# A causal convolution of four taps: first tap by ScalarE, the other three by VectorE as product plus sum in place

## Chip, cores and metric

One core of a Trainium2 chip runs the whole kernel in one launch. The metric is the device time in microseconds, as the median of several runs. The time of the kernel before is 1345.97 us (three runs, 1341.33 to 1346.51).

## What is computed

A perceiver block over four batches. The latents `x` (4, 256, 256) attend with 16 heads of 16 to a context of 4096 rows; the result is added to `x`, normalised, and goes through a Mamba mixer, then through a feed-forward part with quantised weights. The change lies in the mixer's convolution, and the part of the reference around it is this:

```python
xz = x @ in_proj_w.T
xp, z = jnp.split(xz, 2, axis=-1)
xc = jax.lax.conv_general_dilated(xp.transpose(0, 2, 1), conv_w, window_strides=(1,),
        padding=[(D_CONV - 1, 0)], feature_group_count=D_INNER, ...)   # D_CONV = 4, depthwise
xc = (xc + conv_b[None, :, None]).transpose(0, 2, 1)
xa = jax.nn.silu(xc)
dbc = xa @ x_proj_w.T
delta = jax.nn.softplus(dbc[..., :DT_RANK] @ dt_proj_w.T + dt_proj_b)
```

Each of the 512 inner channels has its own four weights, so the convolution is, for each channel, a sum of four shifted rows of 256 positions, each times one number, plus a bias.

## The kernel before

Channels lie on the partitions: 512 channels are four tiles (`e` = 0 to 3) of 128 partitions, each 256 positions long. `xpad` holds the rows with three zeros in front, so tap `t` reads `xpad[:, e, t:t + 256]`. A *half* is two tiles (0 and 1, or 2 and 3).

The attention of batch `b` and the mixer and feed-forward part of batch `b - 1` run in one round. A round is 16 heads (`h`) of 8 steps (`s`), and a position in it is written (h,s). In each step TensorE does two halves of pass 2 (scores into one of the two banks of `ps_s`, line 695), two units of pass 1 (scores of a later head into one of three banks of `ps_m`, line 683), and the product of probabilities and values of the step before (`ps_o`, line 707). ScalarE takes the two exponentials (line 895), and VectorE the two maxima of pass 1 (`tensor_reduce`, line 1191). Pass 2 of a half waits for the exponential two halves back; a unit of pass 1 waits for the maximum three units back.

All else hangs in this frame by a timetable (`_timetable`, from line 73 on): `bank(h, s, ...)` puts a use of one of the two `misc` banks into a step (TensorE fills it), `job(h, s, ...)` puts other work there. The queues are written out in that order: ScalarE does the step's exponentials, then its banks, then its jobs; VectorE does one maximum, the jobs, the other maximum, the banks. GpSimd and SyncE run through the same tables. Each engine does its own queue strictly in order.

The mixer of rounds 1 to 3 has the four parts of the input projection in banks at (1,4) to (1,7), about eight matmuls each (line 790); parts 0 and 1 go to `xpad`, parts 2 and 3 to the gate `zs` (line 975). The eight jobs `tap` lie at (1,5) to (2,3), ScalarE's part at line 987: each writes two tiles with `Identity`, the weight as scale. Tap 0 goes to `xc` with the bias, taps 1 and 3 to `delta`, tap 2 to `u_s`. GpSimd adds each buffer to `xc` (line 1123, 128x1024). The job `silu` at (2,5) follows (lines 992 to 995, with a table load ahead of it and one behind), then `xproj` at (2,7) (line 796). In the same steps stand a K bank at (2,0) (its rest split by GpSimd, lines 1102 and 1109) and a V bank at (2,2). Round 0 has no mixer. The mixer of the last batch follows all rounds alone (`LAST`), with the same queues' order, without attention; there VectorE adds the taps (line 1372).

Of the kernel before, what the change touches and what calls it, by code (L numbers as in the profile page):

```python
# [22 lines left out]
ALU = mybir.AluOpType  # L23
ACT = mybir.ActivationFunctionType
# [4 lines left out]
NQ = 256  # L29
# [40 lines left out]
SETUP, AFTER = -1, B  # L70


def _timetable(b):
# [7 lines left out]
    def job(h, s, *what):  # L81
        jobs.setdefault((h, s), []).append(what)

    def mixer():
        job(0, 2, "o_norm")
        bank(0, 3, "xnT", "out")
        bank(0, 5, "wo", 0)
        bank(0, 6, "wo", 1)
        job(0, 7, "norm_stats", "mix")
        job(1, 0, "norm_ln", "mix")  # L90
        job(1, 1, "norm_rows", "mix")
        bank(1, 2, "xnT", "mix")
        for i, at in enumerate([(1, 4), (1, 5), (1, 6), (1, 7)]):
            bank(*at, "in", i)
        at = iter([(1, 5), (1, 6), (1, 6), (1, 7), (2, 0), (2, 1), (2, 2), (2, 3)])
        for tap in range(4):
            for half in range(2):
                job(*next(at), "tap", tap, half)
        job(2, 5, "silu")
        bank(2, 7, "xproj")  # L100
        bank(3, 1, "dt", 0)
        bank(3, 2, "dt", 1)
        job(3, 4, "softplus_nabs")
        job(3, 5, "softplus_exp")
        job(3, 6, "softplus_u")
        job(3, 7, "softplus_ln")
        job(4, 0, "softplus_sum")
        job(4, 2, "start_y")
        for m in range(2 * NS):
            T = SCAN_FROM + int(SPACING * m)  # L110
            job(T // 8, T % 8, "decay", m // 2, m % 2)
            job((T + 1) // 8, (T + 1) % 8, "state", m // 2, m % 2)
# [91 lines left out]
def has_v(b, h):  # L204
# [4 lines left out]
BANKS = [t[0] for t in TABLES]  # L209
JOBS = [t[1] for t in TABLES]  # L210
MIXER = ("wo", "in", "xproj", "dt", "mixout", "xqT", "gate", "up", "hT", "down")
MIXER_JOBS = ("o_norm", "tap", "silu", "softplus_nabs", "softplus_exp", "softplus_u", "softplus_ln",
              "softplus_sum", "start_y", "decay", "state", "gate_y", "x_scale", "quantise_x", "h_max",
              "h_scale", "quantise_h")

# [66 lines left out]
def nth_mix(b, per, n):  # L282

    return (b - 1) * per + n


def build(nc, x, ctxT, wqT, wkT, wvT, woR, winT, conv_w, conv_b, xprojT, dtwT, dtb, A_log, Dw, woutT,
          wgT, wuT, wdT, ident, out):
    es = ExitStack()
    with es:  # L290
# [6 lines left out]
        def flat(t):  # L297
            return t[:, :, :].rearrange("p a b -> p (a b)")
# [5 lines left out]
        cw_s = sb("cw_s", [P, ET, 4])  # L304
        cb_s = sb("cb_s", [P, ET])
# [50 lines left out]
        xpad = xbuf[:, :].rearrange("p (a b) -> p a b", a=ET)  # L356
# [3 lines left out]
        xc = sb("xc", [P, ET, NQ])  # L360
        y_s = xc
        delta = sb("delta", [P, ET, NQ])
        u_s = sb("u_s", [P, ET, NQ])
# [92 lines left out]
        s_tap = sem("convolution_taps")  # L456
        s_conv = sem("taps_added")
# [35 lines left out]
        def free_wait(eng, b, use):  # L493

            k, n = NTH_USE[b, use]
            eng.wait_ge(s_xfree[k], n)
# [391 lines left out]
        def _(act):  # L888
            f = nc.scalar.activation
# [12 lines left out]
            def work(b, what):  # L902
                kind = what[0]
# [38 lines left out]
                if kind in ("max", "sums"):  # L942
                    full_wait(act, b, what)
                    if kind == "sums" or has_sums(what[1]):
                        head = b * NH + what[1] if kind == "sums" else what[1] - 1
                        last = f(obuf[:, :, (head - 1) % NH, :], ps_x[:, 0:QT * VW].rearrange("p (t w) -> p t w", t=QT),
                                 ACT.Copy)
                    if kind == "max":
                        for t in range(QT):
                            r = 64 + 32 * t  # L950
                            last = f(qp[SROWS:MROWS, what[1] % RING, t * P:(t + 1) * P], ps_x[r:r + 2, P:2 * P], ACT.Copy)
# [19 lines left out]
                if kind == "in":  # L971
                    i = what[1]
                    full_wait(act, b, what)
                    dst = xpad[:, 2 * i:2 * i + 2, 3:] if i < 2 else zs[:, 2 * i - 4:2 * i - 2, :]
# [2 lines left out]
                    act.wait_ge(s_w, 16 * NWEIGHTS)  # L977
                    f(a_s[:, :, :], a_s[:, :, :], ACT.Exp).then_inc(s_alog, 1)
                if kind == "tap":
                    tap, half = what[1:]  # L980
                    if tap == 0:
                        free_wait(act, b, ("in", half))
                    if tap == 3 and half == 0:
                        act.wait_ge(s_conv, nth_mix(b, 3, 1))
                    dst = (xc, delta, u_s, delta)[tap]
                    for e in (2 * half, 2 * half + 1):
                        last = f(dst[:, e, :], xpad[:, e, tap:tap + NQ], ACT.Identity, scale=cw_s[:, e, tap:tap + 1],
                                 bias=cb_s[:, e:e + 1] if tap == 0 else 0.0)
                    last.then_inc(s_tap, 1)
                if kind == "silu":  # L990
                    act.wait_ge(s_conv, nth_mix(b, 3, 3))
                    f(xc[:, :, :], xc[:, :, :], ACT.Silu).then_inc(s_silu, 1)
                    free_wait(act, b, ("in", 3))
                    f(zs[:, :, :], zs[:, :, :], ACT.Silu).then_inc(s_silu, 1)
                    nc.scalar.preload_act_table_set("natural_log_exp_and_others")
# [3 lines left out]
                if kind == "dt":  # L999
                    full_wait(act, b, what)  # L1000
                    for j in range(2):
                        e = 2 * what[1] + j
                        last = f(delta[:, e, :], ps_x[:, j * NQ:(j + 1) * NQ], ACT.Identity, bias=dtb_s[:, e:e + 1])
# [7 lines left out]
                if kind == "decay":  # L1011
                    n, half = what[1:]
# [6 lines left out]
                    for j in range(2):  # L1019
                        e = 2 * half + j  # L1020
                        last = f(a_n[:, j * NQ + 1:(j + 1) * NQ], delta[:, e, 1:], ACT.Exp, scale=a_s[:, e, n:n + 1])  # L1021
# [37 lines left out]
        def _(pool):  # L1059
            g = nc.gpsimd  # L1060
# [9 lines left out]
            def work(b, what):  # L1070
                kind = what[0]
# [11 lines left out]
                if kind in ("weight_scaled", "weight_clipped", "weight_ternary"):  # L1083
                    k, i = what[1:]
                    part, at = raw[k][i], 3 * (2 * k + i)
# [6 lines left out]
                    if kind == "weight_ternary":  # L1092
                        pool.wait_ge(s_wp, at + 2)
                        last = g.tensor_scalar(flat((wg_q, wu_q, wd_q)[k])[:, i * FI:(i + 1) * FI], part, -ROUND, None,
                                               ALU.add).then_inc(s_wp, 1)
# [14 lines left out]
                if kind == "Kx_mid":  # L1110
# [1 line left out]
                    cols = slice(c * 512, (c + 1) * 512)  # L1112
                    pool.wait_ge(s_kxm, what[1] + 1)
                    g.tensor_tensor(kpart[:, 2, t, cols], rest_of[1][:, :], kpart[:, 1, t, cols], ALU.subtract).then_inc(s_kxl, 1)
                if b == AFTER and kind in ("tap", "softplus_sum", "gate_y"):
                    return
                if kind == "tap" and what[1] and what[2]:
                    tap = what[1]
                    pool.wait_ge(s_tap, nth_mix(b, 8, 2 * tap + 2))
                    if tap > 1:  # L1120
                        pool.wait_ge(s_conv, nth_mix(b, 3, tap - 1))
                    src = (None, delta, u_s, delta)[tap]
                    g.tensor_tensor(flat(xc), flat(xc), flat(src), ALU.add).then_inc(s_conv, 1)
                if kind == "softplus_sum":
                    pool.wait_ge(s_sr, nth_mix(b, 1, 1))
                    g.tensor_tensor(flat(delta), flat(delta), flat(hs), ALU.subtract).then_inc(s_du, 1)
# [50 lines left out]
        def _(dve):  # L1177
# [73 lines left out]
            def work(b, what):  # L1251
# [101 lines left out]
                if kind == "softplus_sum":  # L1353
# [6 lines left out]
                    else:  # L1360
# [2 lines left out]
                        v.tensor_tensor(flat(delta), flat(delta), flat(hs), ALU.subtract).then_inc(s_du, 1)  # L1363
                        dve.wait_ge(s_du, nth_mix(b, 2, 1))
                        v.tensor_tensor(flat(u_s), flat(delta), flat(xc), ALU.mult).then_inc(s_du, 1)  # L1365
                if kind == "tap" and b == AFTER and what[1] and what[2]:
                    tap = what[1]
                    dve.wait_ge(s_tap, nth_mix(b, 8, 2 * tap + 2))
                    if tap > 1:
                        dve.wait_ge(s_conv, nth_mix(b, 3, tap - 1))  # L1370
                    src = (None, delta, u_s, delta)[tap]
                    v.tensor_tensor(flat(xc), flat(xc), flat(src), ALU.add).then_inc(s_conv, 1)
                if kind == "gate_y" and b == AFTER:
                    dve.wait_ge(s_y, nth_mix(b, NS, NS))
                    link(v.tensor_tensor(flat(y_s), flat(y_s), ps_s[:, :, :].rearrange("p a b -> p (a b)"), ALU.add))
# [142 lines left out]
```

## Time and profile before

| | |
|---|---|
| median of the runs | 1345.97 us |
| the profiled execution's own time | 1340.68 us |
| its span | 1338.9 us |
| mean granted TensorE clock | 0.946 |
| HBM | 45 GB/s over the span |
| DMA queue 1 | 44.8% of 16 engines |

The profile is of one execution. Rounds 0 to 3 take the time up to about 1180 us, and the tail with the last batch's mixer and feed-forward part takes the rest. Idle time of an engine counts only where something on the path waits for it, so the shares of the page are to be read together with the timelines of the stretches in which the convolution lies: 331 to 353, 635 to 657, 939 to 961 and, in the tail, 1199 to 1213 us.

### The profile page before, as it was taken

What the parts mean: (1) busy time and instruction counts of PE and PEld (TensorE: products, weight loads), DVE (VectorE), ACT (ScalarE), POOL (GpSimd) and SP (SyncE); (2) the same over time, 40 slices, a digit from 0 to 9 for tenths busy, and PEclk for the clock granted to TensorE, in tenths of its full rate; (3) what the DMA queues carried; (4) which work ended last, traced back from release to release, by engine and by line L of the source; (5) the groups of instructions that cost most, each with busy time, mean ns of one, the idle gap of its engine ahead of it and who ended that gap; (6) DMA issues with size and microseconds to landing.
All of it is one profiled execution on the core that took longest, in us unless ns stands there. A gap on an engine that the chain in (4) does not pass through costs nothing.

```text
span 1338.9 us, 23705 instructions
## 1 busy us (share of the span) xinstructions
PE 1147.6 (86%) x8772; PEld 544.8 (41%) x8772; DVE 1028.6 (77%) x1880; ACT 946.2 (71%) x1970; POOL 597.5 (45%) x314
## 2 busy tenths in 40 slices
PE   6899999999889999989889999889899999872553
PEld 3344444445344435345344445345334334341221
DVE  7677977766599997767499997867479998625975
ACT  4486777777888887656888887756878886635422
POOL 5121046711269996111259997101248994001630
PEclk9898999999999999889999999979989999885997
DMA  4767655555446554435346554425345552011210
GB/s 147 97 130 153 103 99 83 95 93 99 73 92 125 119 116 80 66 62 111 57 96 127 119 115 84 73 51 113 51 82 108 99 96 36 1 41 21 70 37 8
DMA packets 67091, 114.79 MB, mean 86 GB/s; under 512 B 18080, under 2 KB 44576, under 8 KB 60416
## 3 DMA queue, kind: packets, MB, share of 16 engines
q1 hardware_dynamic: 66976, 113.27, 44.8%
q8 instruction: 70, 1.15, 0.4%
q14 instruction: 45, 0.37, 0.1%
HBM read 58.55 MB, written 1.18 MB: 45 GB/s over the span
## 4 chain that ended last, share of the span: by engine, by line
PE 45%; DVE 18%; POOL 16%; ACT 10%; issue 8%; DMA 2%; SPq 1%; POOLq 0%; DVEq 0%
PE ps_s L695 11%; PE ps_o L707 10%; PE ps_m L683 9%; POOL xc L1151 5%; DVE mx L1191 4%; ACT prob L895 3%; PE misc L729 3%; POOL hs L1144 3%; POOL wbuf L1144 2%; PE misc L743 2%; DVE wbuf L1391 2%; POOL wbuf L1067 2%; DVE hs L1391 2%; PE misc L790 2%; POOL xbuf L1067 1%
## 5 line engine op out<-in xcount | busy, mean ns | idle before, releaser
L1191 DVE TENSOR_REDUCE mx<-ps_m 128x1 f32<-128x512 f32 x1024 | 663.4, 683 | 201.9 <-PE ps_m L683 198.4
L895 ACT ACTIVATE prob<-ps_s 128x512 f32<-128x512 f32 x1024 | 580.1, 598 | 241.2 <-PE ps_s L695 236.8
L695 PE MATMUL ps_s<-qp,kp 98*128 98x256 bf16 x2048 | 403.5, 279 | 43.4 <-ACT prob L895 40.2
L683 PE MATMUL ps_m<-kp,qp 96*128 96x512 bf16 x1024 | 397.4, 390 | 19.3 <-DVE mx L1191 11.9
L707 PE MATMUL ps_o<-prob,v_all 128*17 128x256 f32 x4096 | 326.2, 391 | 0.1
L695 PEld LDWEIGHTS ps_s<-qp,kp 98*128 98x128 bf16 x2048 | 154.5, 99 | 360.8 <-ACT prob L895 245.2
L1102 POOL TENSOR_TENSOR krest<-krest,kpart 128x512 f32<-128x512 f32 x28 | 32.4, 1158 | 263.0 <-ACT kpart L918 263.0
L1109 POOL TENSOR_TENSOR kpart<-krest,kpart 128x512 bf16<-128x512 f32 x55 | 64.0, 1164 | 190.9 <-ACT kpart L936 187.6
L1067 POOL TENSOR_TENSOR xbuf<-u_s,bc 128x1024 f32<-128x1024 f32 x32 | 78.9, 2466 | 131.5 <-DVE u_s L1365 110.0
L707 PEld LDWEIGHTS ps_o<-prob,v_all 128*17 128x17 f32 x4096 | 68.2, 95 | 163.0 <-issue 140.4
L683 PEld LDWEIGHTS ps_m<-kp,qp 96*128 96x128 bf16 x1024 | 100.5, 98 | 58.2 <-DVE mx L1191 34.0
L1021 ACT ACTIVATE misc<-delta,a_s 128x255 f32<-128x255 f32 x192 | 83.5, 472 | 10.1 <-DVE wbuf L1391 6.4
L1067 POOL TENSOR_TENSOR wbuf<-u_s,bc 128x1024 f32<-128x1024 f32 x32 | 75.4, 2356 | 13.6 <-DMA bc<-bc_scratch 13.5
L1391 DVE TENSOR_TENSOR_SCAN hs<-misc,wbuf 128x512 f32<-128x512 f32 x48 | 58.4, 1216 | 9.2 <-issue 9.2
L1391 DVE TENSOR_TENSOR_SCAN wbuf<-misc,xbuf 128x512 f32<-128x512 f32 x48 | 58.4, 1216 | 6.6 <-POOL xbuf L1067 4.3
L743 PE MATMUL misc<-wv_s,ctx_c 128*128 128x128 f32 x448 | 59.4, 275 | 3.4 <-ACT kpart L918 3.4
L743 PEld LDWEIGHTS misc<-wv_s,ctx_c 128*128 128x128 f32 x448 | 58.5, 192 | 6.4 <-issue 4.5
L729 PE MATMUL misc<-ctx_c,wk_s 128*128 128x512 f32 x106 | 58.2, 631 | 3.0 <-DMA ctx_c<-in_ctxT 3.0
L1144 POOL TENSOR_TENSOR hs<-hs,bc 128x1024 f32<-128x1024 f32 x24 | 56.6, 2360 | 2.4 <-DVE hs L1391 2.4
L1151 POOL TENSOR_TENSOR xc<-xc,hs 128x1024 f32<-128x1024 f32 x24 | 56.6, 2356 | 1.9
L1151 POOL TENSOR_TENSOR xc<-xc,wbuf 128x1024 f32<-128x1024 f32 x24 | 56.5, 2355 | 1.9
L1144 POOL TENSOR_TENSOR wbuf<-wbuf,bc 128x1024 f32<-128x1024 f32 x24 | 56.5, 2356 | 0.0
(215 smaller groups left out, 1207.9 us busy)
## 6 DMA issues: line engine op xcount, KB each, us to landing
kp<-kpart SPq DMA_DIRECT2D x378, 128.0 KB, 3.3
ctx_c<-in_ctxT SPq DMA_DIRECT2D x109, 256.0 KB, 3.3
bc<-bc_scratch SPq DMA_DIRECT2D x128, 128.0 KB, 3.5
qp<-qpart SPq DMA_DIRECT2D x384, 8.0 KB, 3.2
wbuf<-in_winT SPq DMA_DIRECT2D x4, 1024.0 KB, 7.0
x_next<-in_x SPq DMA_DIRECT2D x8, 256.0 KB, 3.1
wbuf<-in_wgT SPq DMA_DIRECT2D x2, 512.0 KB, 4.3
out<-xm SPq DMA_DIRECT2D x4, 256.0 KB, 2.2
```

What stands on the lines that cost most here:

```text
L683: mm(ps_m[:, U % 3, :], qp[0:SROWS, slot, t * P:(t + 1) * P], kp[0:SROWS, slot, c * 512:(c + 1) * 512], start=True, stop=True).then_inc(s_ ...
L695: last = mm(ps_s[:, i % 2, j * NQ:(j + 1) * NQ], kp[0:MROWS, slot, k * P:(k + 1) * P], qp[0:MROWS, slot, :], start=True, stop=True)
L707: last = mm(ps_o[32 * j:32 * j + VW, 0:NQ], v_all[:, h, 4 * s + j, :], prob[:, s % 2, j * NQ:(j + 1) * NQ], start=(s == 0), stop=(s == STE ...
L729: last = mm(ps_x[:, :], wk_s[:, t * P:(t + 1) * P], src, start=True, stop=True)
L743: last = mm(ps_x[:, j * P:(j + 1) * P], src[:, j * P:(j + 1) * P], wv_s[:, t * P:(t + 1) * P], start=True, stop=True)
L895: f(prob[:, T % 2, half * 512:(half + 1) * 512], ps_s[:, i % 2, :], ACT.Exp).then_inc(s_exp, 1)
L1021: last = f(a_n[:, j * NQ + 1:(j + 1) * NQ], delta[:, e, 1:], ACT.Exp, scale=a_s[:, e, n:n + 1])
L1067: g.tensor_tensor(inputs[n % 2][:, :, :], u_s[:, :, :], bc[:, n % 2, 0:1, :].broadcast_to([P, ET, NQ]), ALU.mult).then_inc(s_dBu, 1)
L1144: g.tensor_tensor(h_n[:, :, :], h_n[:, :, :], bc[:, n % 2, 1:2, :].broadcast_to([P, ET, NQ]), ALU.mult).then_inc(s_hc, 1)
L1151: g.tensor_tensor(flat(y_s), flat(y_s), flat(h_n), ALU.add).then_inc(s_y, 1)
L1191: v.tensor_reduce(mx[:, head % 2, t, c:c + 1], ps_m[:, U % 3, :], AX_X, ALU.max).then_inc(s_red, 1)
L1391: v.tensor_tensor_scan(flat(h_n)[:, span], last_decays[n % 2][half] if b == AFTER else decay[:, :], flat(inputs[n % 2])[:, span], 0.0, ALU ...
```

## The change

ScalarE keeps the first tap with the bias, now one job per half at (1,5) and (1,6). The other three taps become six jobs `conv` at (1,6) to (2,3) on VectorE, each of two `scalar_tensor_tensor` instructions that multiply a shifted row by its weight and add `xc`, into `xc`. GpSimd's three sums (in the tail, VectorE's) are gone, and `delta` and `u_s` are no longer used for taps. The semaphores count two first taps and six conv jobs for each mixer, and the Silu waits for the sixth.

```diff
-        at = iter([(1, 5), (1, 6), (1, 6), (1, 7), (2, 0), (2, 1), (2, 2), (2, 3)])
-        for tap in range(4):
+        job(1, 5, "tap", 0)
+        job(1, 6, "tap", 1)
+        at = iter([(1, 6), (1, 7), (2, 0), (2, 1), (2, 2), (2, 3)])
+        for tap in range(1, 4):
             for half in range(2):
-                job(*next(at), "tap", tap, half)
+                job(*next(at), "conv", tap, half)
...
                 if kind == "tap":
-                    tap, half = what[1:]
-                    if tap == 0:
-                        free_wait(act, b, ("in", half))
-                    if tap == 3 and half == 0:
-                        act.wait_ge(s_conv, nth_mix(b, 3, 1))
-                    dst = (xc, delta, u_s, delta)[tap]
+                    half = what[1]
+                    free_wait(act, b, ("in", half))
                     for e in (2 * half, 2 * half + 1):
-                        last = f(dst[:, e, :], xpad[:, e, tap:tap + NQ], ACT.Identity, scale=cw_s[:, e, tap:tap + 1],
-                                 bias=cb_s[:, e:e + 1] if tap == 0 else 0.0)
+                        last = f(xc[:, e, :], xpad[:, e, 0:NQ], ACT.Identity, scale=cw_s[:, e, 0:1], bias=cb_s[:, e:e + 1])
                     last.then_inc(s_tap, 1)
                 if kind == "silu":
-                    act.wait_ge(s_conv, nth_mix(b, 3, 3))
+                    act.wait_ge(s_conv, nth_mix(b, 6, 6))
...
-                if kind == "tap" and what[1] and what[2]:
-                    tap = what[1]
-                    pool.wait_ge(s_tap, nth_mix(b, 8, 2 * tap + 2))
-                    if tap > 1:
-                        pool.wait_ge(s_conv, nth_mix(b, 3, tap - 1))
-                    src = (None, delta, u_s, delta)[tap]
-                    g.tensor_tensor(flat(xc), flat(xc), flat(src), ALU.add).then_inc(s_conv, 1)
...
+                if kind == "conv":
+                    tap, half = what[1:]
+                    if tap == 1:
+                        dve.wait_ge(s_tap, nth_mix(b, 2, half + 1))
+                    else:
+                        dve.wait_ge(s_conv, nth_mix(b, 6, 2 * (tap - 2) + half + 1))
+                    for e in (2 * half, 2 * half + 1):
+                        last = v.scalar_tensor_tensor(xc[:, e, :], xpad[:, e, tap:tap + NQ], cw_s[:, e, tap:tap + 1],
+                                                      xc[:, e, :], ALU.mult, ALU.add)
+                    last.then_inc(s_conv, 1)
```

## Rows read from the trace of the kernel before

**Rows 1.** The page, part 1: busy us of each engine (share) and instructions.

```profile
PE 1147.6 (86%) x8772; PEld 544.8 (41%) x8772; DVE 1028.6 (77%) x1880; ACT 946.2 (71%) x1970; POOL 597.5 (45%) x314
```

**Rows 2.** Busy by window, two of three rounds: stretch, length, engines (instructions), clock, DMA.

```profile
331.74:348.18 16.44, 14.14 (x114) 6.82 (x113) 9.48 (x18) 16.31 (x37) 8.62 (x5) 1.00 0.50 83
...
939.16:955.59 16.43, 14.13 (x114) 6.82 (x113) 9.47 (x18) 16.30 (x36) 8.61 (x5) 1.00 0.50 84
```

**Rows 3.** Timeline of ScalarE: start, length, line, operation, [idle before].

```profile
332.31 1.09 ACT L987 ACTIVATE xc<-xbuf,cb_s,cw_s 128x256 f32<-128x256 f32 x2
333.31 0.89 ACT L987 ACTIVATE delta<-xbuf,cw_s 128x256 f32<-128x256 f32 x2
...
345.98 2.18 ACT L895 ACTIVATE prob<-ps_s 128x512 f32<-128x512 f32 x4
348.18 1.28 ACT L992 ACT_TABLE_LOAD   x1
```

**Rows 4.** Timeline of TensorE, batch 1, pass 2 of steps (2,0) to (2,5).

```profile
334.97 0.38 PE L695 MATMUL ps_s<-qp,kp 98*128 98x256 bf16 x2 [0.29 <-ACT prob L895]
...
340.18 0.39 PE L695 MATMUL ps_s<-qp,kp 98*128 98x256 bf16 x2 [1.22 <-ACT prob L895]
...
344.36 0.39 PE L695 MATMUL ps_s<-qp,kp 98*128 98x256 bf16 x2 [0.15 <-ACT prob L895]
...
346.64 0.39 PE L695 MATMUL ps_s<-qp,kp 98*128 98x256 bf16 x2 [0.63 <-ACT prob L895]
...
347.13 0.39 PE L695 MATMUL ps_s<-qp,kp 98*128 98x256 bf16 x2
```

**Rows 5.** Timeline of TensorE, batch 0, pass 2 of steps (2,0) and (2,4).

```profile
78.41 0.39 PE L695 MATMUL ps_s<-qp,kp 98*128 98x256 bf16 x2
...
86.81 0.39 PE L695 MATMUL ps_s<-qp,kp 98*128 98x256 bf16 x2
```

**Rows 6.** Timelines of VectorE, then GpSimd, in the stretch of batch 1.

```profile
334.15 0.69 DVE L1191 TENSOR_REDUCE mx<-ps_m 128x1 f32<-128x512 f32 x1 [1.60 <-PE ps_m L683]
...
338.00 1.29 DVE L1191 TENSOR_REDUCE mx<-ps_m 128x1 f32<-128x512 f32 x2 [0.41 <-PE ps_m L683]
...
338.98 1.16 POOL L1102 TENSOR_TENSOR krest<-krest,kpart 128x512 f32<-128x512 f32 x1
```

**Rows 7.** Setup timelines, VectorE and GpSimd; line 1434 (min/median/max ns).

```profile
16.32 1.28 DVE L1342 TENSOR_TENSOR xbuf<-xbuf,qpart 128x256 f32<-128x256 f32 x1
...
17.95 0.43 DVE L1344 TENSOR_TENSOR qpart<-xbuf,qpart 128x256 bf16<-128x256 f32 x1
...
16.16 1.15 POOL L1109 TENSOR_TENSOR kpart<-wbuf,kpart 128x512 bf16<-128x512 f32 x1 [1.09 <-DVE kpart L1325]
...
L1434 DVE SCALAR_TENSOR_TENSOR xm<-misc,f_os,xm x8: 474/480/484, 583.8 to 1335.8; 128x256 f32<-128x256 f32 x8
```

**Rows 8.** Timelines of the tail: TensorE, ScalarE, VectorE.

```profile
1195.88 9.27 PE L790 MATMUL misc<-xnT,wbuf 128*128 128x256 f32 x32 [0.73 <-issue]
...
1203.96 1.08 ACT L987 ACTIVATE xc<-xbuf,cb_s,cw_s 128x256 f32<-128x256 f32 x2
...
1210.32 1.28 ACT L992 ACT_TABLE_LOAD   x1
1211.68 1.06 ACT L992 ACTIVATE xc<-xc 128x1024 f32<-128x1024 f32 x1
...
1210.42 1.23 DVE L1372 TENSOR_TENSOR xc<-xc,delta 128x1024 f32<-128x1024 f32 x1 [0.46 <-ACT delta L987]
```

**Rows 9.** A window with the clock; TensorE's timeline, twice; the chain of work.

```profile
353.50:354.00 0.50, 0.50 (x3) 0.14 (x3) 0.00 (x0) 0.49 (x3) 0.00 (x0) 0.68 0.00 0
...
354.19 3.35 PE L796 MATMUL misc<-xc,xp_s 128*48 128x256 f32 x8
...
1212.79 3.65 PE L796 MATMUL misc<-xc,xp_s 128*48 128x256 f32 x8 [7.63 <-ACT xc L992]
...
328.12 1.73 PE misc L790 x8
```

More of the change, by code:

```diff
@@ L211 @@
 MIXER = ("wo", "in", "xproj", "dt", "mixout", "xqT", "gate", "up", "hT", "down")
-MIXER_JOBS = ("o_norm", "tap", "silu", "softplus_nabs", "softplus_exp", "softplus_u", "softplus_ln",
+MIXER_JOBS = ("o_norm", "tap", "conv", "silu", "softplus_nabs", "softplus_exp", "softplus_u", "softplus_ln",
               "softplus_sum", "start_y", "decay", "state", "gate_y", "x_scale", "quantise_x", "h_max",
@@ L1114, in work @@
                     g.tensor_tensor(kpart[:, 2, t, cols], rest_of[1][:, :], kpart[:, 1, t, cols], ALU.subtract).then_inc(s_kxl, 1)
-                if b == AFTER and kind in ("tap", "softplus_sum", "gate_y"):
+                if b == AFTER and kind in ("softplus_sum", "gate_y"):
                     return
-                if kind == "tap" and what[1] and what[2]:
-                    tap = what[1]
-                    pool.wait_ge(s_tap, nth_mix(b, 8, 2 * tap + 2))
-                    if tap > 1:
-                        pool.wait_ge(s_conv, nth_mix(b, 3, tap - 1))
-                    src = (None, delta, u_s, delta)[tap]
-                    g.tensor_tensor(flat(xc), flat(xc), flat(src), ALU.add).then_inc(s_conv, 1)
                 if kind == "softplus_sum":
@@ L1365, in work @@
                         v.tensor_tensor(flat(u_s), flat(delta), flat(xc), ALU.mult).then_inc(s_du, 1)
[L1366 to L1372, printed above, removed]
+                if kind == "conv":
[8 more added lines that the diff above has]
+                    last.then_inc(s_conv, 1)
                 if kind == "gate_y" and b == AFTER:
```

## The prediction

> **What bounds the kernel now.** I read the page's busy line first [rows 1]: TensorE is busy for 86% of the span, VectorE for 77%, ScalarE for 71%, GpSimd for 45%. Averages decide nothing here, because the convolution lies in one short stretch of each of batches 1 to 3 and once more in the tail. So I went to those stretches. In the busy times by window [rows 2], each of the three stretches of 16.44 us (the first and the last are shown) has ScalarE busy for 16.31 us and VectorE for only 9.48 us. There ScalarE is the bound, the same way three times. The ScalarE timeline [rows 3] shows why: pairs of taps stand among the exponentials with no idle between them, up to the Silu's table load at 348.18. The TensorE timeline [rows 4] gives what this costs: four times a pass 2 waits for an exponential (0.29, 1.22, 0.15 and 0.63 us), because a score bank comes free only when its exponential is done. In the tail nothing else runs, and the chain of work that ended last goes through the taps, the last sum and the Silu.
>
> **The change, stretch of a round.** ScalarE loses six pairs of taps, (1,0) to (3,1). A pair shows 0.89 us, of which 0.09 lies under the next instruction, so about 0.80 of queue each: 6 x 0.80 = 4.8 us off ScalarE. Not all of that is gained: TensorE is next. The same steps stand in batch 0, head 2, with the same K and V banks and no taps [rows 5]: from pass 2 of step (2,0) to that of (2,4) they took 86.81 - 78.41 = 8.40 us. With taps they took 344.36 - 334.97 = 9.39 us [rows 4]. That is 0.99 us less. The stall ahead of them (0.29) and the one behind (0.63 at step (2,5)) also go, since ScalarE, 4.8 us lighter, has its exponentials done by then: 0.29 + 0.99 + 0.63 = 1.91. Idle is counted from modelled ends, which hide some 0.07 us at each of the two outer stalls; with that 2.05. I take 2.0 us a round. The low end, without the outer stalls, is 1.0; the high end, if all four idles go with 0.07 each on top, is 2.29 + 0.28 = 2.6. The last exponential before the Silu began at 347.56 when its scores came (347.13 + 0.39), so the table load at 348.18 moves with TensorE, by the same 2.0.
>
> What lies behind the Silu is unchanged work with unchanged waits: it slides as a whole. I cost the slide at nothing lost; if a later wait has its own date, the gain of that round is gone (a rival below). No DMA is issued, moved or dropped; SyncE's queue doesn't see the jobs. GpSimd loses three sums a round. Behind the first of them stands its share of the K split (338.98 [rows 6]); nobody waits for that in this stretch, so nothing is gained by its coming sooner. The two buffers given up free nobody, as their next writers come after the Silu.
>
> **What VectorE takes on.** Twelve products with sum, 128x256 float32, two operands in SBUF and a scale per partition. The trace has none of that shape. Nearest rows [rows 7]: a tensor_tensor of 128x256 from SBUF took 0.43 us; a scalar_tensor_tensor of 128x256 with a scale per partition, one operand in PSUM, 0.48 us. I take 0.48, the same operation. Of this about 0.08 overlaps the next (one reduce takes 0.69 us, two take 1.29 [rows 6]), so 0.40 of queue; bounds are 0.34 from the 0.43 row and 0.48 with no overlap. Twelve are 4.8 us a round, in a stretch where VectorE idled for 16.44 - 9.48 = 7.0 us.
>
> Does that push anything? The new waits: conv (1,0) and (1,1) wait for the first taps, the second of which ends at 332.31 + 1.09 = 333.40 [rows 3]. Behind the waiting VectorE stands the second reduce of step (1,7), which started at 334.15 when its scores came [rows 6]; 0.80 us of conv (1,1) from 333.45 ends at 334.25, so 0.1 us is added at most. From 333.45 to the reduce that TensorE needs for its last pass 1 of step (2,5) there are ten reduces of 0.60 and ten new instructions of 0.40: 333.45 + 6.0 + 4.0 + 0.1 = 343.55. TensorE asks for it at 347.13 - 2.0 + 0.2 = 345.3. Slack 1.7 us: VectorE stays off the path, though near it. The later conv waits are for halves written one pair before: met on arrival. The Silu waits for conv (3,1), two steps ahead of it.
>
> **What speaks against it.** GpSimd still runs two K instructions in this stretch (1.16 us each, [rows 6]). In the setup a VectorE tensor_tensor of 128x256 with both operands in SBUF took 1.28 us with GpSimd's K split beside it (16.16 to 17.31), against 0.43 for the like one at 17.95 [rows 7]: it finished only after GpSimd did. So a conv instruction can be held for up to 1.16 us, twice a round. That is 2.3 us against a slack of 1.7: 0.6 back per round if both hit, and about 0.8 where VectorE also waits for scores in between. The first of the two now reaches GpSimd at 338.98 less the 0.36 of the first stall, about 338.6, beside conv (2,1) of step (2,1); the second comes about when conv (3,1) ends. I expect one hit a round, inside the slack: price nothing.
> The Trainium skill states this as a rule (page "SBUF — State Buffer", section "SBUF: two separate sides"): a VectorE operation with two SBUF inputs and a GpSimd operation that reads SBUF exclude each other for a whole instruction, and the first one wins. The setup rows agree with it; by it the change puts twelve instructions of the excluding kind beside GpSimd's K work, where the maxima they stand among read PSUM and exclude nobody; the sum would then lose what the sentences above work out from the rows, 0 to 0.8 us a round.
>
> **The tail.** The second first-tap pair ends at 1203.96 + 1.08 = 1205.04. Then VectorE has ten instructions left: the last begins at 1205.08 + 9 x 0.40 = 1208.68 and ends at 1209.16, Silu at 1209.2. Before the change the Silu begins at 1211.68, behind six more pairs of taps and the sum of 1210.42 [rows 8]. Its table load began at 1210.32 ahead of the last sum, so it isn't held by the wait; with the input projection ending at 1195.88 + 9.27 = 1205.15 and its last copy at about 1205.8, it is over by 1207.1. Gain 2.5 us, 1.8 with 0.48 of queue a piece and 3.1 with 0.34.
>
> **Sum.** 3 x 2.0 + 2.5 = 8.5 us. Against the profiled execution's own 1340.7 (span 1338.9 and 1.8 around it) that is 1332.2. The profiled one is the fastest of those shown; against the median of 1345.97 it is 1337.5, which I predict. Bounds: 3 x 1.0 + 1.8 = 4.8 and 3 x 2.6 + 3.1 = 10.9. A measurement of this kernel tells about 0.5%, 6.7 us, from no change, so the point is 1339.2.
>
> **Rivals.**
> - The clock moves it. TensorE stood idle during each Silu block, and the granted clock fell to 0.50 just after work resumed (0.68 in the half microsecond from 353.50), so that the eight matmuls of xproj took 3.35 us, and 3.65 in the tail, where eight of 128x256 float32 at full clock take 1.73 [rows 9]. The fall lags the idle and isn't tied to an instruction. With other starting times it may miss xproj: 1.7 us less at up to four places, 1337.5 - 6.8 = 1331. It may equally last into the next steps, which takes back about as much. For: in the tail the Silu comes 2.5 us nearer to TensorE's last matmul. Against: in the rounds the idle itself stays as long as it was.
> - GpSimd holds VectorE twice a round, late enough to count: 3 x (2.0 - 0.8) + 2.5 = 6.1, so 1340.
> - Time saved in the rounds is lost at a later wait with its own date (head loads, the B and C rows), and only the tail keeps it: 1345.97 - 2.5 = 1343.5. For it: TensorE at 86% and the recurrence's own pace in between. Against: the three rounds repeat to 0.01 us, and no transfer of theirs is started by a clock.
> - VectorE becomes the bound, the side of slower. Place: steps (1,7) to (2,5). It decides from p where 333.45 + 6.1 + 10 p reaches the 347.36 at which that pass 1 ran before: p = 0.78 us. If each new instruction costs the 1.28 us of the held one [rows 7], the stretch ends at 352.4, 5.0 later, three times, and the tail's Silu stands at 1205.1 + 12.8 = 1217.9, 6.2 later: 21 us, 1367. Against it: the 0.48 row of the same operation.
> - The change does nothing that counts, as TensorE sets the stretch in spite of the stalls: 1346.
>
> **How the numbers follow.** Forecast 0.55 (its own range 1334 to 1341, of which 0.45 lies below 1339.2); clock in my favour 0.14 (1331); twice held 0.12 (1340, 0.03 of it below the point); only the tail 0.10; no effect 0.05; VectorE the bound 0.04. Faster: 0.45 + 0.14 + 0.03 = 0.62. Slower 0.04, with 0.01 for the clock against me: 0.05. The rest, 0.33, is the same. The range goes from 1329, the clock's good case with part of the upper bound, to 1344, tail only.
>
> **What the profile will show.** No stall of pass 2 at steps (2,0), (2,4) and (2,5), one of about 0.5 us at (2,2); the Silu's table load about 18.1 us behind the third in-projection instead of 348.18 - 328.12 = 20.1 [rows 3, 9]; ScalarE idle in the stretch by 2 to 3 us; VectorE near 9.5 + 4.8 = 14.3 us busy in it; the tail's Silu about 4.2 us after the second first-tap pair; conv instructions at 0.48 us, one pair a round longer by up to 1.1. Wrong if conv instructions cost over 0.78, if reduces hold pass 1 in steps (2,2) to (2,5), or if the distance between the Silus of two batches hasn't shrunk by those 2 us.

## The result, and the profile after

The changed kernel takes 1332.06 us in the median of 20 runs (1327.62 to 1339.69), the kernel before 1342.67 us in as many runs beside it (1331.81 to 1354.93). The ratio is 0.9947 with a 95% interval of 0.9927 to 0.9967: 0.5% faster, and clear of no change. Ratios here and below are estimated from the runs in the faster of the chip's two states alone (of the kernel with the new convolution in the tail only, one run of 1795.44 us at a mean granted clock of 0.554 is left out, and three runs of before, 1349.3 to 1354.9 us, in the second of the later series), so they aren't the quotients of the medians, which is 0.9921 here. The forecast of 1337.5 against 1345.97 is a ratio of 0.9937, inside that interval. The profiled execution has a span of 1331.2 us where the one before had 1338.9.

The page's busy line, which answers to [rows 1], has ScalarE 17 us lower, GpSimd 20 us lower and VectorE 17 us higher:

```profile
PE 1150.2 (86%) x8772; PEld 545.6 (41%) x8772; DVE 1045.2 (79%) x1925; ACT 929.0 (70%) x1922; POOL 577.1 (43%) x305
```

The stretch of batch 1 again by window, from 3.78 us behind the start of the third input projection part, as in [rows 2], to the Silu's table load:

```profile
332.94:347.27 14.33, 13.89 (x114) 6.92 (x113) 12.65 (x24) 12.15 (x24) 2.62 (x2) 1.00 0.49 86
```

It is 14.33 us long instead of 16.44, and TensorE, busy for 13.89 of them, is now the bound. ScalarE has 2.2 us idle, VectorE 1.7. (The VectorE figure isn't slack; the part on the prediction comes back to it.) The ScalarE timeline, which answers to [rows 3]:

```profile
333.51 1.09 ACT L985 ACTIVATE xc<-xbuf,cb_s,cw_s 128x256 f32<-128x256 f32 x2
334.62 1.10 ACT L897 ACTIVATE prob<-ps_s 128x512 f32<-128x512 f32 x2
...
344.63 1.09 ACT L897 ACTIVATE prob<-ps_s 128x512 f32<-128x512 f32 x2
346.17 1.09 ACT L897 ACTIVATE prob<-ps_s 128x512 f32<-128x512 f32 x2 [0.45 <-PE ps_s L697]
347.27 1.28 ACT L989 ACT_TABLE_LOAD   x1
```

Behind the first tap of the second half (333.51) come exponentials and copies alone. The last pair at 346.17 starts when its scores come, and the table load stands at 347.27. The TensorE timeline, which answers to [rows 4, 5]; the first row is the third part of the input projection:

```profile
329.16 1.89 PE L792 MATMUL misc<-xnT,wbuf 128*128 128x256 f32 x8
...
335.80 0.39 PE L697 MATMUL ps_s<-qp,kp 98*128 98x256 bf16 x2
...
340.24 0.39 PE L697 MATMUL ps_s<-qp,kp 98*128 98x256 bf16 x2 [0.44 <-ACT prob L897]
...
344.20 0.39 PE L697 MATMUL ps_s<-qp,kp 98*128 98x256 bf16 x2
...
345.74 0.39 PE L697 MATMUL ps_s<-qp,kp 98*128 98x256 bf16 x2
```

The same view of before has these two rows, the first of batch 1, the second of batch 0, step (2,2):

```profile
327.96 1.89 PE L790 MATMUL misc<-xnT,wbuf 128*128 128x256 f32 x8
...
82.85 0.39 PE L695 MATMUL ps_s<-qp,kp 98*128 98x256 bf16 x2 [0.44 <-ACT prob L895]
```

From the third part to the table load it is 347.27 - 329.16 = 18.11 us after the change, and was 348.18 - 327.96 = 20.22. From pass 2 of step (2,0) to that of (2,4) it is 344.20 - 335.80 = 8.40 us, to the hundredth what batch 0 took without any tap. The idle at steps (2,0), (2,4) and (2,5) is gone, and the one of 0.44 us at (2,2), behind the K copies, stands as it does in batch 0 (82.85).

VectorE, then GpSimd, in that stretch, which answers to [rows 6, 7]:

```profile
337.05 0.87 DVE L1363 SCALAR_TENSOR_TENSOR xc<-xbuf,cw_s,xc 128x256 f32<-128x256 f32 x2
...
339.45 1.77 DVE L1363 SCALAR_TENSOR_TENSOR xc<-xbuf,cw_s,xc 128x256 f32<-128x256 f32 x2
...
342.35 0.86 DVE L1363 SCALAR_TENSOR_TENSOR xc<-xbuf,cw_s,xc 128x256 f32<-128x256 f32 x2
...
339.77 1.17 POOL L1099 TENSOR_TENSOR krest<-krest,kpart 128x512 f32<-128x512 f32 x1 [15.86 <-ACT kpart L920]
344.77 1.44 POOL L1106 TENSOR_TENSOR kpart<-krest,kpart 128x512 bf16<-128x512 f32 x1 [3.83 <-ACT kpart L938]
```

Two conv instructions take 0.87 us: 0.48 alone (median 0.477 of the ten in this stretch), 0.40 of queue. The pair of conv (2,1) takes 1.77, since GpSimd's K instruction of 339.77 stands beside it. The same 1.77 us came in each round.

The tail, which answers to [rows 8, 9]: TensorE, ScalarE, VectorE.

```profile
1193.88 9.43 PE L792 MATMUL misc<-xnT,wbuf 128*128 128x256 f32 x32 [0.73 <-issue]
1208.42 3.65 PE L798 MATMUL misc<-xc,xp_s 128*48 128x256 f32 x8 [5.11 <-ACT xc L989]
1212.58 1.96 PE L806 MATMUL misc<-xn,hs 16*128 16x256 f32 x8 [0.51 <-issue]
...
1202.12 1.08 ACT L985 ACTIVATE xc<-xbuf,cb_s,cw_s 128x256 f32<-128x256 f32 x2
...
1203.97 1.28 ACT L989 ACT_TABLE_LOAD   x1
1207.31 1.06 ACT L989 ACTIVATE xc<-xc 128x1024 f32<-128x1024 f32 x1 [2.06 <-DVE xc L1363]
...
1203.23 4.05 DVE L1363 SCALAR_TENSOR_TENSOR xc<-xbuf,cw_s,xc 128x256 f32<-128x256 f32 x10 [0.84 <-ACT xc L985]
```

From the input projection to the Silu it is 1207.31 - 1193.88 = 13.43 us, before 15.80. The table load is over at 1205.25 and the Silu waits 2 us for the last conv instruction. Added up, the distances that the change touches have lost 2.11, 2.09, 2.09 and 2.37 us, 8.7 us in all. The spans of the two profiled executions differ by 7.7 us. That this is less need not be a loss behind a wait: from the table load of one round to the third part of the next, where both kernels have the same code, the times were 283.3, 283.7 and (to the tail) 240.3 us before, and 289.5, 286.2 and 234.7 after. The last two sections come back to that.

### The profile page after: what moved, and what is told of

Read it like the earlier page. It is cut to its first block, busy times and chain, and to the rows that moved or that the text cites. A ratio compares the mean times of both kernels' runs of the same rounds, so it can differ in the third digit from the quotient of the medians.

```text
span 1331.2 us, 23685 instructions
## 1 busy us (share of the span) xinstructions
PE 1150.2 (86%) x8772; PEld 545.6 (41%) x8772; DVE 1045.2 (79%) x1925; ACT 929.0 (70%) x1922; POOL 577.1 (43%) x305
## 4 chain that ended last, share of the span: by engine, by line
PE 49%; DVE 18%; POOL 13%; ACT 8%; issue 8%; DMA 2%; SPq 1%; POOLq 0%; DVEq 0%
PE ps_s L697 12%; PE ps_o L709 12%; PE ps_m L685 10%; DVE mx L1181 4%; POOL xc L1141 4%; PE misc L731 3%; POOL hs L1134 2%; PE misc L745 2%; ACT prob L897 2%; PE misc L792 2%; POOL wbuf L1134 2%; DVE wbuf L1384 2%; DVE hs L1384 2%; POOL xbuf L1064 1%; POOL wbuf L1064 1%
```

## The experiments

Two distances serve throughout, because they repeat far better than times of single runs, which spread over 15 us: the round to 0.02 us, the tail to some 0.3 (13.26 to 13.53 us in seven of the eight profiled executions that have the new tail with ScalarE's first tap, 13.79 in the eighth). The *round* is from the first matmul of the third input projection part to the Silu's table load (before 20.2, after 18.1). The *tail* is from the input projection to the Silu (before 15.8, after 13.4). Ratios are to the kernel before, in runs on the same chip.

**Rounds only.** ScalarE and VectorE do the old convolution in the tail, the new one in rounds 1 to 3:

```diff
-MIXER_JOBS = ("o_norm", "tap", "conv", "silu", "softplus_nabs", "softplus_exp", "softplus_u", "softplus_ln",
+MIXER_JOBS = ("o_norm", "old_tap", "silu", "softplus_nabs", "softplus_exp", "softplus_u", "softplus_ln",
...
+                if kind == "old_tap" and b == AFTER:
+                    tap, half = what[1:]
...
+                    dst = (xc, delta, u_s, delta)[tap]
```

> The new convolution in rounds 1 to 3 only, the old one in the tail. My theory: each round loses the 2.1 us that TensorE stood behind ScalarE's taps, so from the third part of the input projection to the Silu's table load it takes 18.1 us (20.2 before), and the tail keeps its 15.8 us from the input projection to the Silu. Sum 6.3 us less than before. Rival (the tail brings most of it): rounds at 20.2, under 2 us in all.

The round is at 18.12 us in all three rounds, the tail at 15.75. TensorE and ScalarE, batch 1, then the tail:

```profile
326.84 1.89 PE L796 MATMUL misc<-xnT,wbuf 128*128 128x256 f32 x8
...
344.96 1.28 ACT L1004 ACT_TABLE_LOAD   x1
...
1194.13 9.07 PE L796 MATMUL misc<-xnT,wbuf 128*128 128x256 f32 x31 [0.73 <-issue]
...
1209.88 1.06 ACT L1004 ACTIVATE xc<-xc 128x1024 f32<-128x1024 f32 x1
```

The distances are the expected ones, and so in these distances the change's two parts are independent. The time is not as expected: a ratio of 0.9986 (0.9954 to 1.0017), with 0.9953 expected, just outside. The mean granted clock of its ten runs is 0.938, the lowest of all kernels that do no more work than before (0.945 for 31 runs of before). By the distances, what is missing lies in stretches that the edit doesn't touch.

**Tail only.** The reverse: the old convolution in the rounds.

```diff
+                if kind == "first_tap" and b == AFTER:
...
+                if kind == "conv" and b == AFTER:
+                    tap, half = what[1:]
```

> The new convolution in the tail only, the old one in rounds 1 to 3. My theory: rounds at 20.2 us as before; the tail's input projection to Silu takes 13.4 us instead of 15.8, so 2.4 us less than before in all. Rival (the tail brings most): 6 us or more.

Rounds 20.22, 20.23 and 20.23 us, the tail 1216.50 - 1202.71 = 13.79 in the profiled execution, of which 0.4 us is an input projection of TensorE at the lower clock in part. The ratio is 0.9958 (0.9922 to 0.9994), where 0.9982 was expected: inside the interval. By the distances the tail is worth its 2 us and not most of the gain. The times alone would say the reverse: in the mean, this kernel took 6.2 us less than before and the one with the rounds only 2.1 (2.4 and 6.3 by the distances). Their mean granted clocks, 0.948 and 0.938, differ the same way, and ten runs of each can't settle a split that small.

**ScalarE's taps kept.** The changed kernel, and ScalarE goes on doing taps 1 to 3 in the rounds, for nobody:

```diff
+                if kind == "idle_tap":
+                    tap, half = what[1:]
+                    for e in (2 * half, 2 * half + 1):
+                        f((delta, u_s)[half][:, e, :], xpad[:, e, tap:tap + NQ], ACT.Identity, scale=cw_s[:, e, tap:tap + 1],
+                          bias=0.0)
```

> The changed kernel, but ScalarE still does its six further pairs of taps where they were, into delta and u_s, where nobody reads them; VectorE does the convolution, GpSimd's sums stay out. My theory (ScalarE's 4.8 us a round are what TensorE waited for): the rounds are back at 20.2 us from third input projection part to table load, or above by what VectorE adds, the tail at 15.7, the time within 1 us of before. Rival (GpSimd's sums held something, ScalarE had room): 18.1 us a round and 2.1 us a round still gained.

TensorE and ScalarE, batch 1:

```profile
327.84 1.89 PE L796 MATMUL misc<-xnT,wbuf 128*128 128x256 f32 x8
...
348.05 1.28 ACT L998 ACT_TABLE_LOAD   x1
```

The round is back at 20.21 us, with VectorE's twelve instructions in it and GpSimd's sums out. So the 2.1 us are ScalarE's relief: taking GpSimd's sums out is worth nothing by itself, and VectorE's new work costs nothing as long as ScalarE is the bound. The tail was misjudged in what I wrote: the idle taps are not among the tail's work, so it stands at 13.34 us as in the changed kernel. The ratio, 0.9961 (0.9927 to 0.9995), allows for that tail's 2.4 us, which is 0.9982; it doesn't show it by itself.

**Conv instructions twice.** Each conv instruction of the rounds is followed by a second one that nobody reads:

```diff
+                        if b != AFTER:
+                            last = v.scalar_tensor_tensor(delta[:, e, :], xpad[:, e, tap:tap + NQ],
+                                                          cw_s[:, e, tap:tap + 1], xpad[:, e, 0:NQ], ALU.mult, ALU.add)
```

> The changed kernel with every conv instruction of rounds 1 to 3 followed by a second one of the same kind and shape whose result (in delta) nobody reads, so VectorE has 24 a round. My theory (VectorE's slack of some 1.7 us, break-even at 0.78 us a conv instruction): 0.40 more per instruction uses it up, the last pass 1 of step (2,5) is held by the maxima, and the distance from the third input projection part to the table load is 20.4 to 21.5 us; the round's gain is gone. Rival (VectorE's idle time, 7.0 us before, takes it): 18.1 to 18.5 us.

TensorE, then ScalarE, batch 1:

```profile
328.76 1.89 PE L792 MATMUL misc<-xnT,wbuf 128*128 128x256 f32 x8
...
345.44 0.39 PE L685 MATMUL ps_m<-kp,qp 96*128 96x512 bf16 x1 [0.91 <-DVE mx L1181]
...
348.31 0.38 PE L685 MATMUL ps_m<-kp,qp 96*128 96x512 bf16 x1 [1.00 <-DVE mx L1181]
...
349.56 1.28 ACT L989 ACT_TABLE_LOAD   x1
```

The round is 349.56 - 328.76 = 20.80 us in batch 1 and 21.21 in the two others. TensorE's pass 1 of steps (2,4) and (2,5) stands 0.91 and 1.00 us behind the maxima, the wait that the slower rival named, and the ratio is 1.005 (1.002 to 1.0081). So VectorE's slack is limited, as was reckoned. With 0.80 us of queue for each conv the round's whole gain is lost and 0.6 to 1.0 us more.

**Away from GpSimd's instruction.** Conv (2,1) moved one step back:

```diff
-        at = iter([(1, 6), (1, 7), (2, 0), (2, 1), (2, 2), (2, 3)])
+        at = iter([(1, 6), (1, 7), (2, 0), (2, 2), (2, 2), (2, 3)])
```

> The changed kernel with conv (2,1) moved from step (2,1) to step (2,2), away from GpSimd's K instruction. My theory (one conv pair a round is held for 0.9 us by GpSimd, inside VectorE's slack): that pair takes 0.9 us instead of 1.8, and neither the 18.1 us from the third input projection part to the table load nor the time moves. Rival (the meeting is paid for): 0.5 us or more less per round, 17.6 or under.

VectorE and GpSimd, batch 1:

```profile
340.82 1.66 DVE L1363 SCALAR_TENSOR_TENSOR xc<-xbuf,cw_s,xc 128x256 f32<-128x256 f32 x4
...
339.10 1.16 POOL L1099 TENSOR_TENSOR krest<-krest,kpart 128x512 f32<-128x512 f32 x1 [15.86 <-ACT kpart L920]
```

Four conv instructions at (2,2) now take 1.66 us, each 0.40 of queue, and the 0.9 us of being held is gone. The round stays at 18.12, 18.12 and 18.11 us, the ratio is 0.9938 (0.9907 to 0.9968), as that of the changed kernel. The meeting is real and costs nothing here.

**First tap on VectorE too.** ScalarE has no tap left:

```diff
+                if kind == "tap":
+                    half = what[1]
+                    free_wait(dve, b, ("in", half))
+                    for e in (2 * half, 2 * half + 1):
+                        last = v.tensor_scalar(xc[:, e, :], xpad[:, e, 0:NQ], cw_s[:, e, 0:1], cb_s[:, e:e + 1],
+                                               ALU.mult, ALU.add)
+                    last.then_inc(s_tap, 1)
```

> The changed kernel with the first tap on VectorE too (product plus bias), ScalarE has no tap left. My theory (TensorE sets the rounds now, VectorE and ScalarE have slack there): rounds stay at 18.1 us. In the tail the taps no longer stand behind ScalarE's copies: VectorE's first tap of the second half ends at about 7.3 us behind the start of the input projection, twelve conv instructions of 0.40 follow, Silu at 12.2 us instead of 13.4. 1.2 us less in all. Rival (ScalarE is still the bound in the rounds): rounds at 17.0 or under. Rival (VectorE is the bound): 18.5 or more.

VectorE and ScalarE in the tail:

```profile
1194.52 0.74 DVE L1356 TENSOR_SCALAR xc<-xbuf,cw_s,cb_s 128x256 f32<-128x256 f32 x2 [1.37 <-ACT xbuf L977]
1195.17 4.83 DVE L1366 SCALAR_TENSOR_TENSOR xc<-xbuf,cw_s,xc 128x256 f32<-128x256 f32 x12
...
1197.95 1.28 ACT L985 ACT_TABLE_LOAD   x1
1200.04 1.06 ACT L985 ACTIVATE xc<-xc 128x1024 f32<-128x1024 f32 x1 [0.80 <-DVE xc L1366]
```

Rounds 18.12 us, tail 12.05: as expected. 1.3 us is too little for the times to show: the ratio is 0.9922 (0.9895 to 0.9949), and in a second series, with this expectation:

> The kernel with the first tap on VectorE once more. My theory: 1.2 to 1.4 us less than the changed kernel beside it, all of it in the tail (12.05 against 13.4 us), too little to tell from the times alone. Rival (the 0.9922 of before in its first runs was more than the tail): 3 us or more less.

0.9931 (0.99 to 0.9963), with 0.9926 for the changed kernel beside it. The larger gain of the first series was chance: in the mean of the second it took 0.8 us more than the changed kernel beside it, with a standard error of 1.6. The expectations overlooked one thing that the traces of both series show. TensorE stood still for only 3.85 us ahead of the tail's xproj, where it was 5.11 in the changed kernel, and xproj took 1.93 us at a granted clock of 1.00 instead of 3.65 us at 0.50. By the traces the tail so gains 3.0 us and not 1.3; the times don't show that either.

**Unused matmuls behind the Silu.** TensorE gets work while it stands still, into the bank that xproj overwrites:

```diff
+            def fillers(b, n):
+                k = NTH_USE[b, ("xproj",)][0]
+                fill_wait(pe, b, ("xproj",))
+                for i in range(n):
+                    mm(misc[k][:, 0:NQ], xp_w[:, 0:P], xp_w[:, 0:NQ], start=True, stop=True)
...
+                        if b and (h, s) == (2, 7):
+                            fillers(b, 12)
                         pass2(b, h, s, 0)
```

with `xp_w = wq_s[:, 0, :]`, and 21 of them ahead of xproj in the tail.

> The changed kernel plus unused matmuls (128x256 float32, into the bank of xproj, which overwrites them): twelve ahead of the pass 2 of step (2,7) that stands behind the Silu block, and 21 in the tail between input projection and xproj. My theory (the granted clock falls because TensorE stands still there, and xproj then pays 3.65 us instead of 2.0): clock 1.00 through xproj in the rounds, xproj at 2.0 us or under, 1.7 us less per round and in the tail, 5 to 7 us less than the changed kernel in all. Rival (the falls come whatever TensorE does there, or turn up elsewhere): xproj at full clock or not, no time gained.

TensorE, batch 1:

```profile
347.96 5.45 PE L707 MATMUL misc<-wq_s 128*128 128x256 f32 x24
353.25 0.38 PE L698 MATMUL ps_s<-qp,kp 98*128 98x256 bf16 x2
...
353.78 1.93 PE L806 MATMUL misc<-xc,xp_s 128*48 128x256 f32 x8
```

xproj is down from 3.65 to 1.93 us, in all four places. But one such matmul fills 0.44 us of the queue and leaves two records in the trace. I had read 0.22 us from a row of eight records, which are four matmuls. (By the kernel's loops the input projection part, xproj and the step behind it have four matmuls each in their eight records, where the texts ahead of the result say eight matmuls.) Twelve run 5.3 us, and pass 2 comes 353.25 - 345.86 = 7.4 us behind the table load instead of 352.53 - 347.27 = 5.3. What xproj gains in a round is lost to the fillers: it ends 9.85 us behind the table load, in the changed kernel 9.88. In the tail the 21 run 9.2 us, and xproj begins 1210.55 - 1205.55 = 5.00 us behind the Silu's start instead of 1208.42 - 1207.31 = 1.11, so that it ends 2.2 us later. The ratio is 0.9962 (0.994 to 0.9985). The changed kernel wasn't run in this series; against the one with conv (2,1) moved, which was, it is 3.2 us more in the mean, with a standard error of 1.3. So it is with the first tap on VectorE as well:

> Both of the last two together: first tap on VectorE and the unused matmuls. My theory: gains add, 6 to 8 us less than the changed kernel, 14 to 16 less than the kernel before. Rival: as for each alone.

0.995 (0.9929 to 0.997), with rounds at 18.12 and the tail at 11.99. Hence the same with half as many:

> As the run with unused matmuls, but six in the rounds and ten in the tail, since one took 0.44 us and the twelve ran on for 2.2 us behind the moment at which pass 2 was free to go. My theory: six take 2.65 us and fit in the 3.1 us in which TensorE stands still, xproj runs at full clock (1.93 us instead of 3.65) and nothing is held: 1.7 us less a round and 1.7 or more in the tail, 5 to 8 us less than the changed kernel. Rival (the clock's falls turn up elsewhere for what is saved here): xproj at 1.93 us, but no more than 2 us less in all.

TensorE, batch 1, then tail:

```profile
347.13 2.86 PE L707 MATMUL misc<-wq_s 128*128 128x256 f32 x12
...
350.84 1.93 PE L806 MATMUL misc<-xc,xp_s 128*48 128x256 f32 x8
...
1194.96 1.93 PE L806 MATMUL misc<-xc,xp_s 128*48 128x256 f32 x8 [0.80 <-ACT xc L1001]
1197.64 1.96 PE L814 MATMUL misc<-xn,hs 16*128 16x256 f32 x8 [0.76 <-issue]
```

Six take 2.86 us and end 0.9 us before xproj starts. xproj now ends 352.77 - 345.03 = 7.7 us behind the table load, where it was 9.9 in the changed kernel, 2.1 us sooner a round. The ratio is 0.9887 (0.9849 to 0.9925); the mean of its six runs is 1326.0 us against 1331.3 for the changed kernel beside it, 5.3 less with a standard error of 1.8. The distances would give 3 x 2.1 and 1.7 in the tail, 8.1 us; whether the rest is noise or a loss behind xproj stays open. The last kernel has both, with eight in the tail:

> First tap on VectorE and six unused matmuls a round, eight in the tail. My theory: 1.2 us less than the run with the matmuls alone, 6 to 9 us less than the changed kernel. Rival: as there.

0.9873 (0.983 to 0.9916), in the mean 1324.1 us: 7.2 less than the changed kernel, with a standard error of 2.5. It has the lowest mean of the study and beats both kernels; that it beats the run before it is not shown. The changed kernel in that series:

> The changed kernel itself once more, beside the others on the same chip. My theory: 18.1 us in the rounds, 13.4 in the tail, 8 to 9 us less than before in the mean of many runs (0.9935 of it), with the mean granted clock as low as in its first runs (0.941 against 0.945), if that is a trait of the kernel. Rival (the lower clock was chance): 0.944 or more.

0.9926 (0.9897 to 0.9954), with distances of 18.12, 18.12, 18.13 and 13.29 us and a mean clock of 0.942. In all its 30 runs of both series the mean clock is 0.9410 and the mean time 1332.4 us (standard error 0.6); in the 81 runs of before of the three later series, 0.9442 and 1341.2 us (0.6). That is 8.8 us less (8.4 without the three runs that the ratios leave out), with a standard error of 0.9, where the distances say 8.7. In the first series alone it is 9.4 us between the means and 10.6 between the medians, so that the close agreement is in part chance.

## Why the prediction was right, step by step

- *ScalarE bounds the stretch, TensorE is next.* Right, and shown by keeping the taps (20.21 us) and by the 8.40 us that now stand in batch 1 too, the same as in batch 0. Reckoned 2.0 us a round, measured 2.1. The comparison with batch 0's head 2 carried this: it gave the floor that the sum of 4.8 us off ScalarE alone would have missed by more than half.
- *A conv instruction costs 0.48 us, 0.40 of queue.* Right to the hundredth. The row of the same operation with one operand in PSUM was the one to take; the tensor_tensor of 0.43 us was too low.
- *VectorE stays off the path, with 1.7 us of slack and break-even at 0.78 us.* Right in the outcome, much too generous in the slack. At the last pass 1 of step (2,5) nothing of it is left in the changed kernel: the weight load of that pass 1 waits for a maximum, 0.16 us, and the matmul comes 0.04 us late, in all three rounds.

```profile
346.45 0.10 PEld L685 LDWEIGHTS ps_m<-kp,qp 96*128 96x128 bf16 x1 [0.16 <-DVE mx L1181]
```

By its letter this is one of the signs of being wrong that the prediction named, at a size that costs nothing measurable. The sum had put ten maxima and ten conv instructions at 10.1 us. They took 346.39 - 334.63 = 11.76 (the second of the three maxima from 345.12 ends at 346.39): 0.90 us are the instruction held by GpSimd, and 0.65 are two waits for scores (0.33 and 0.32), which the sum left out. With conv (2,1) moved away from GpSimd the same maximum ended only 0.07 us ahead of its pass 1 (345.67 and 345.74), since VectorE then waited 0.75 us for scores instead. In the run with each conv instruction twice, the arithmetic put the round 0.2 us above before and the runs 0.6 to 1.0; the instruction that GpSimd held, 1.00 us instead of 0.48 at 339.81 there, is 0.5 of it. So the break-even lies below 0.78.

- *GpSimd holds one conv pair a round, unpaid.* Right: 0.9 us, at the place named, and moving it away changed nothing in the round. The second K instruction meets conv (3,1), but there VectorE is first and GpSimd takes 1.44 us instead of 1.16. The rule of the Trainium skill (page "SBUF — State Buffer", section "SBUF: two separate sides"), that the first one keeps the other out, agrees with both meetings, 339.77 and 344.77. Its price was inside the slack, but used up most of what there was.
- *The tail gains 2.5 us.* Measured 2.4. The ten conv instructions took 4.05 us (reckoned 4.08), and the table load wasn't held by the wait.
- *What lies behind slides as a whole, at nothing lost.* Right in the sum, in the mean of many runs (8.8 us against 8.7), but not piece by piece. The prediction's own sign, a distance between the Silus of two batches shorter by 2 us, did not appear: the table loads lie 303.5 and 303.9 us apart before, 307.6 and 304.3 after, and 303.2 and 304.2 in the second series of the changed kernel. A part of this repeats. These rows run from 3 to 12 us behind the table load of batch 1, before and after:

```profile
351.18:360.18 9.00, 6.75 (x37) 2.72 (x38) 2.35 (x4) 5.83 (x12) 0.00 (x0) 0.81 0.03 5
...
350.27:359.27 9.00, 6.74 (x25) 2.43 (x26) 1.39 (x2) 4.75 (x10) 0.00 (x0) 0.62 0.01 2
```

The granted clock there is 0.62 instead of 0.81. It is 0.62 in all 18 rounds of the six profiled executions with rounds of 18.1 us (two of the changed kernel, two with the first tap on VectorE, rounds only, conv (2,1) moved), and 0.81 in eight of the nine rounds of the three with rounds of 20.2 us (before, tail only, taps kept). The exponential that begins 360.54 - 348.18 = 12.36 us behind the table load before begins 360.93 - 347.27 = 13.66 behind it after; over all those rounds it is 12.4 (13.3 in the ninth) against 13.2 to 13.7. So 0.8 to 1.3 us of a round's 2.1 are lost there at once. Further on the rounds of 20.2 us lose more: three of the nine had another fall about 16 us behind the table load, which cost 2.6 us, and none of the 18 others had it. At the start of head 4 both stand level again in the mean, 30.3 and 30.2 us behind the table load. That the sum comes out at 8.8 us thus rests on gains and losses of the clock that cancel, which the prediction didn't reckon; that part is luck.

- *The clock as a rival.* It was named with the right place and only half the right direction. xproj didn't escape: it takes 3.65 us at 0.50 in all rounds, 0.06 to 0.3 us more than before. But behind it in the tail the next four matmuls took 1.96 us (line 806) where before had this row (line 804):

```profile
1216.95 3.75 PE L804 MATMUL misc<-xn,hs 16*128 16x256 f32 x8 [0.51 <-issue]
```

The escape that the rival described did come in the tail of the kernel with the first tap on VectorE (1.93 us, in both series).

- *The level.* 1337.5 was reckoned from the median of three runs, 1345.97. Twenty runs have 1342.67, so 3.3 us of the 5.4 us between forecast and result are the small sample of before. The other 2.1 are the difference between the medians, 10.6 us where 8.5 was forecast.

## What to carry to other kernels

When work moves from the engine that bounds a stretch to one with idle time, look for a stretch of the same kernel with the same frame and without that work: its length is the floor, and the gain is the difference to it, not the work moved. Then reckon the receiving engine's slack from the point at which somebody waits for it, not from its idle time; here 7.0 us of idle were 1.7 us of slack by the reckoning and, with waits for operands and one held instruction between, under 0.1 us by the trace. And where runs spread more than the gain, distances between two fixed instructions show in one execution where it was made, which the times of ten runs can't; the times of many runs still have to say whether the distances reach the end.

## What wasn't expected of the hardware

Identical code took different times with TensorE's granted clock. From the last round's Silu table load to the tail's input projection the kernels have the same code; those with unused matmuls, which have six or twelve more there, are left aside. The stretch took 234.7 us in the changed kernel and 235.0 in its second series, 234.9 and 234.7 in the two series with the first tap on VectorE, and 235.9 with the tail only. It took 239.0 to 240.3 us in the five others: before (240.3), rounds only, taps kept, conv instructions twice, and conv (2,1) moved. It isn't a fixed trait of a kernel: the two with six unused matmuls took 234.5 and 239.2. Two stretches of 10 us in the feed-forward part, 180 and 190 us behind the table load, changed kernel (234.7 us) first:

```profile
1139.16:1149.16 10.00, 8.56 (x78) 3.63 (x71) 9.08 (x22) 6.81 (x16) 0.00 (x0) 1.00 0.01 2
1149.16:1159.16 10.00, 9.43 (x79) 3.76 (x76) 9.06 (x21) 8.20 (x17) 0.00 (x0) 1.00 0.00 0
```

and the same for the kernel with conv (2,1) moved, whose stretch took 239.0 us:

```profile
1137.27:1147.27 10.00, 8.61 (x51) 3.71 (x51) 7.05 (x20) 4.40 (x10) 0.00 (x0) 0.60 0.00 0
1147.27:1157.27 10.00, 10.00 (x78) 3.93 (x77) 7.62 (x13) 7.49 (x14) 0.00 (x0) 0.89 0.01 2
```

The third number from the right is the clock: 1.00 and 1.00 against 0.60 and 0.89. Over the 81 runs of before, time and mean clock go together (correlation -0.90, 9.2 us per 0.01), and over the 30 of the changed kernel as well (-0.92, 9.0). So most of the spread of the times goes with the clock. Behind the Silu the falls come where TensorE has just stood still, and giving it work there brought the clock of xproj back to 1.00. But standing still in part doesn't decide it alone, as the stretches above show: in the 5 us ahead of 1139 us in the one kernel and of 1137 us in the other, TensorE was busy for 3.92 us at a clock of 1.00, and the clock fell behind the second only. The changed kernel's clock is lower by 0.003 than that of before. By the 9.2 us per 0.01 this would be 2.9 us, so that at equal clocks its gain might be larger than 8.8 us; what the lower clock costs in all isn't settled. The rounds behind the Silu, with 0.62 instead of 0.81, are one place where it is lower. Why it falls there for longer, and why the rounds-only kernel has 0.938, stays open.
